# A macaron transformer block on eight cores: another order in the prologue, and FF 2's head with bias on GpSimd, LN3 in pairs and own x1 buffers

### Which function is being tuned?

```python
def ffn(x):                                   # x is layernormed
    gf = sigmoid(gelu(gelu(x.mean(tokens) @ gw1 + gb1) @ gw2 + gb2) @ gw3 + gb3)   # global net
    out = x
    for _ in range(3):                        # the coupling net, three cycles
        h = gelu(out @ w1 + b1); h = gelu(h @ w2 + b2); h = gelu(h @ w3 + b3)
        tf = sigmoid(h @ w4 + b4)             # one number per token
        out = out + (0.1 + ar * (0.7 * gf + 0.3 * tf - 0.5) * 2) * twist(out)
    return out
x = x + 0.5 * ffn(layernorm(x))
x = x + lora_proj(softmax_attention(lora_qkv(layernorm(x))))
x = x + 0.5 * ffn(layernorm(x))
```

### What does the change do?

- Prologue: six tiles instead of four are transposed on TensorE, one 1024-column PSUM place is moved, and the orders of the groups, the column sums and the nets are rewritten. The global net stands between the second and the third net. Two more x tiles are loaded ahead of the second layer's weights, and the global net's weights ahead of tiles 8 to 15.
- x1 gets five buffers instead of two; three rotate, tiles 14 and 15 have their own. GpSimd adds the projection's bias to x1.
- LN3 of tiles 12 to 15: the inverse deviation is worked out for two tiles at once on VectorE, and ScalarE applies it.
- FF 2's head: the global net stands between the first and the second net; its mean (`gm`) is split from its coefficients (`gc`). In the last part of attention the projection's two parts run four key tiles earlier.

```diff
 def tensor_order(f):
     if f == "f1":
-        yield from [("tp", 0), ("tp", 1), *uv(0, 0, 1, 2, 3, 4, 5, 6, 7), ("tp", 2), ("tp", 3)]
-        yield from net(0, 0, (uv(1, 0), uv(1, 1), uv(1, 2)))
-        yield from [*uv(1, 3, 4, 5), *(("gs", t) for t in range(4)), *uv(1, 6, 7)]
-        yield from net(1, 0, (uv(2, 0), uv(2, 1), uv(2, 2)))
-        yield from [*uv(2, 3, 4, 5), *(("gs", t) for t in range(4, 8)), *uv(2, 6, 7)]
-        yield from net(2, 0, ([("gs", 8), ("gs", 9)], [("gs", 10), ("gs", 11)], [("gs", t) for t in range(12, 16)]))
-        yield from [("gc",), *uv(3, 0, 1, 2, 3)]
+        yield from [("tp", 0), ("tp", 1), *uv(0, 0, 1, 2, 3, 4, 5, 6, 7), ("tp", 2), ("gs", 0), ("gs", 1), ("gs", 2),
+                    ("tp", 3), *uv(1, 0, 1, 2, 3), ("gs", 3), ("tp", 4), *uv(1, 4, 5), ("gs", 4), ("tp", 5),
+                    *uv(1, 6, 7), ("gs", 5)]
+        yield from net(0, 0, (uv(2, 0), uv(2, 1), [("gs", 6), ("gs", 7), *uv(2, 2)]))
+        yield from [*uv(2, 3, 4), ("gs", 8), ("gs", 9), *uv(2, 5)]
+        yield from net(1, 0, (uv(2, 6), uv(2, 7), [("gs", 10), ("gs", 11)]))
+        yield from [*(("gs", t) for t in range(12, 16)), ("gc",)]
+        yield from net(2, 0, (uv(3, 0), uv(3, 1), uv(3, 2, 3)))
...
     else:
...
-                    ("gs", 12), *uv(0, 5), ("proj", 28), ("proj", 29), ("gs", 13), *uv(0, 6), ("proj", 30),
-                    ("proj", 31), ("gs", 14), *uv(0, 7), *uv(1, 0, 1), ("gs", 15), *uv(1, 2, 3)]
-        yield from net(0, 0, (uv(1, 4), uv(1, 5), uv(1, 6, 7)))
-        yield from [*net(1, 0, (uv(2, 0), uv(2, 1), uv(2, 2))), ("gc",)]
+                    *uv(0, 5), ("proj", 28), ("proj", 29), ("gs", 12), *uv(0, 6), ("proj", 30), ("proj", 31), ("gs", 13),
+                    *uv(0, 7), *uv(1, 0, 1, 2), ("gs", 14), ("gs", 15)]
+        yield from net(0, 0, (uv(1, 3), uv(1, 4), [("gc",)]))
+        yield from uv(1, 5, 6, 7)
+        yield from net(1, 0, (uv(2, 0), uv(2, 1), uv(2, 2)))
...
 def scalar_order(f):
...
+        yield from [("g", 0, 0, 0), ("g", 0, 0, 1), ("v", 0, 0), ("ap3", 12), ("ap3", 13), ("v", 0, 1), ("ap3", 14),
+                    ("ap3", 15), ("g", 1, 0, 0)]
         yield from net(0, 0)
+        yield from [("gc",), ("g", 1, 0, 1), ("v", 1, 0), ("g", 0, 1, 0), ("g", 0, 1, 1), ("v", 1, 1)]
+        yield from [*net(1, 0), ("g", 2, 0, 0)]
...
 def vector_order(f):
...
-        yield from [("u", 0, 0), ("u", 0, 1), *(("proj", gi) for gi in range(24, 32)),
-                    ("u", 1, 0), ("u", 1, 1), ("gs", 11), ("gc",), ("z", 0, 1), ("u", 2, 0),
+        yield from [("u", 0, 0), ("u", 0, 1), *(("proj", gi) for gi in range(24, 28)), ("rs3", 12),
+                    *(("proj", gi) for gi in range(28, 32)), ("rs3", 14), ("u", 1, 0), ("gs", 11), ("gm",),
+                    ("u", 1, 1), ("gc",), ("z", 0, 1), ("u", 2, 0),
...
-    xr = [kb("xr%d" % i, [128, D], F32, 90 + 4 * i) for i in range(2)]
+    xr = [kb("xr%d" % i, [128, D], F32, o) for i, o in enumerate((90, 94, 102, 44, 48))]
...
-    NTP = 4
+    NTP = 6
...
-    TPB = (2048, 3072)
+    TPB = (2048, 1024)
...
+            elif what == "ap3":
+                t, = of
+                act.wait_ge(sem("f2rs"), t // 2 - 5)
+                act.wait_ge(sem("gs"), NT + t - 1)
+                wait_xt(act, t - 2, "f2")
+                act.activation(xn3[t % 2][:], xr[slot(t)][:], AF.Identity, bias=one(nmr, t), scale=one(rs, t)
+                               ).then_inc(sem("f2ap"), 1)
...
             elif what == "x2":
                 t, = of
                 sp_x2(sp, t)
-                if t + 2 < NT:
-                    load_x1(sp, t + 2)
...
     PARTS = {8: (0, 1, 2, 3), 12: (4, 5, 6, 7)}
+    PARTS_LAST = {4: (0, 1, 2, 3), 8: (4, 5, 6, 7)}
+
+    def slot(t):
+
+        return t % 3 if t < 14 else t - 11
...
     def dve_proj(dve, gi, o):
...
         if half == 0:
-            dve.wait_ge(sem("xr%d" % (t % 2)), 16 * (t // 2 + 1))
-            if t == 0:
-                dve.wait_ge(sem("BP"), 16)
-            dve.tensor_tensor(x[:], x[:], BP[:], ALU.add)
+            dve.wait_ge(sem("xb"), t + 1)
...
+        if half == 1 and t < 12:
             dve_rstd1(dve, mv, rs, t)
...
+    def pool_bias(pool, t):
+
+        pool.wait_ge(sem("xr%d" % slot(t)), 16 * (t // 3 + 1 if t < 14 else 1))
+        if t == 0:
+            pool.wait_ge(sem("BP"), 16)
+        pool.tensor_tensor(xr[slot(t)][:], xr[slot(t)][:], BP[:], ALU.add).then_inc(sem("xb"), 1)
...
-            load_xp(pool, 2)
-            load_xp(pool, 3)
+            for t in range(2, 6):
+                load_xp(pool, t)
             pool.dma_start(cut(wcn2[:]), rows(cw2)).then_inc(sem("w2"), 16)
-            load_xp(pool, 4)
-            load_xp(pool, 5)
             pool.dma_start(cut(wcn3[:]), rows(cw3)).then_inc(sem("w3"), 16)
-            for t in range(6, 12):
-                load_xp(pool, t)
+            load_xp(pool, 6)
+            load_xp(pool, 7)
             load_global_weights(pool, "f1")
-            for t in range(12, 16):
+            for t in range(8, 16):
                 load_xp(pool, t)
```

More of the change, by code:

```diff
@@ L169, in scalar_order @@
         yield from [("ap", 0), ("xe", 0), ("ap", 1), ("xe", 1), ("g", 0, 0, 0), ("g", 0, 0, 1), ("v", 0, 0), ("ap", 2),
-                    ("ap", 3), ("v", 0, 1), ("xe", 2), ("xe", 3)]
-        yield from net(0, 0)
[L172 to L187, removed]
+                    ("ap", 3), ("v", 0, 1), ("xe", 2), ("xe", 3), ("ap", 4), ("ap", 5), ("g", 1, 0, 0), ("xe", 4),
@@ new lines, in scalar_order @@
+                    ("g", 1, 0, 1), ("xe", 5), ("ap", 6), ("v", 1, 0), ("ap", 7), ("v", 1, 1), ("ap", 8)]
+        yield from net(0, 0, ([("ap", 9)], [("ap", 10)], [("g", 2, 0, 0)]))
+        yield from [("ap", 11), ("g", 2, 0, 1), ("v", 2, 0), ("ap", 12), ("ap", 13)]
+        yield from net(1, 0, ([("v", 2, 1)], [("ap", 14)], [("ap", 15)]))
+        yield "gc",
+        yield from net(2, 0, ([("g", 0, 1, 0)], [("g", 0, 1, 1)], [("g", 1, 1, 0), ("g", 1, 1, 1), ("g", 3, 0, 0)]))
+        yield from net(0, 1, ([("v", 3, 0)], [], [("g", 3, 0, 1)]))
@@ new lines, in scalar_order @@
+        yield from net(1, 1, ([("v", 3, 1)], [], [("g", 0, 2, 0), ("g", 0, 2, 1)]))
+        yield from [("g", 2, 1, 0), ("g", 2, 1, 1)]
+        yield from net(0, 2)
+    else:
+        yield from [("g", 0, 0, 0), ("g", 0, 0, 1), ("v", 0, 0), ("ap3", 12), ("ap3", 13), ("v", 0, 1), ("ap3", 14),
+                    ("ap3", 15), ("g", 1, 0, 0)]
+        yield from net(0, 0)
+        yield from [("gc",), ("g", 1, 0, 1), ("v", 1, 0), ("g", 0, 1, 0), ("g", 0, 1, 1), ("v", 1, 1)]
+        yield from [*net(1, 0), ("g", 2, 0, 0)]
@@ L216, in vector_order @@
     if f == "f1":
-        yield from [("st", 0), ("st", 1), ("rs", 0), ("neg", 0), ("neg", 1), ("u", 0, 0), ("st", 2), ("u", 0, 1), ("st", 3),
[4 rows of a table removed]
-    else:
-        yield from [("u", 0, 0), ("u", 0, 1), *(("proj", gi) for gi in range(24, 32)),
-                    ("u", 1, 0), ("u", 1, 1), ("gs", 11), ("gc",), ("z", 0, 1), ("u", 2, 0),
+        yield from [("st", 0), ("st", 1), ("rs", 0), ("neg", 0), ("neg", 1), ("u", 0, 0), ("u", 0, 1), ("st", 2),
[4 rows of a table added]
+    else:
+        yield from [("u", 0, 0), ("u", 0, 1), *(("proj", gi) for gi in range(24, 28)), ("rs3", 12),
+                    *(("proj", gi) for gi in range(28, 32)), ("rs3", 14), ("u", 1, 0), ("gs", 11), ("gm",),
+                    ("u", 1, 1), ("gc",), ("z", 0, 1), ("u", 2, 0),
                     ("z", 1, 1), ("u", 2, 1), ("z", 0, 2)]
@@ L245, in sync_order @@
     if f == "f1":
[L246 to L250, removed]
+        yield from [("h", 0, 0, 0), ("h", 0, 0, 1), ("h", 1, 0, 0), ("h", 1, 0, 1), ("xt", 6), ("xt", 7), ("xt", 8),
+                    ("h", 2, 0, 0), ("xt", 9), ("h", 2, 0, 1), *(("xt", t) for t in range(10, 16)), ("h", 0, 1, 0),
+                    ("h", 0, 1, 1), ("h", 1, 1, 0), ("h", 1, 1, 1), ("h", 3, 0, 0), ("h", 3, 0, 1), ("h", 0, 2, 0),
+                    ("h", 0, 2, 1), ("h", 2, 1, 0), ("h", 2, 1, 1)]
     else:
-        yield from [("x2", 12), ("x2", 13), ("h", 0, 0, 0), ("h", 0, 0, 1), ("x2", 14), ("x2", 15),
+        yield from [("h", 0, 0, 0), ("h", 0, 0, 1), ("x2", 12), ("x2", 13), ("x2", 14), ("x2", 15),
                     ("h", 1, 0, 0), ("h", 1, 0, 1)]
@@ L493, in pe_ffn @@
                 if t >= 2:
-                    pe.wait_ge(sem("xe"), t - 1)
+                    pe.wait_ge(sem("xe"), t)
                 for c in range(CH):
-                    o = TPB[t % 2] + c * TL
+                    o = TPB[t == 1] + c * TL
                     mm = pe.matmul(PS[0:128, o:o + TL], xnp[t % NXP][:, c * 128:(c + 1) * 128], ident[:],
@@ L629, in act_ffn @@
                 act.wait_ge(sem("tp"), t + 1)
-                act.activation(xt_tile(t), PS[0:128, TPB[t % 2]:TPB[t % 2] + D].rearrange("p (c t) -> p c t", c=CH), AF.Copy
+                act.activation(xt_tile(t), PS[0:128, TPB[t == 1]:TPB[t == 1] + D].rearrange("p (c t) -> p c t", c=CH), AF.Copy
```

(52 more changed lines are left out.)

### Where does the old version spend its time?

How to read it: one execution, slowest core, us unless ns; L and a number is a source line. 1 busy time by engine, 2 the same in 40 slices (tenths; PEclk the granted TensorE clock), 3 DMA queues, 4 the chain that set the end, 5 groups by cost and what they waited for, 6 DMA issues and landing times.

```text
span 1465.5 us, 23161 instructions; the slowest of 8 cores (1449.0 to 1465.5 us)
## 1 busy us (share of the span) xinstructions
PE 1231.7 (84%) x7814; PEld 566.1 (39%) x7814; DVE 785.6 (54%) x1499; ACT 888.2 (61%) x1143; POOL 76.7 (5%) x108
## 2 busy tenths in 40 slices
PE   4557579989968999988899999999999886999962
PEld 2234356655423333322223323333323343566651
DVE  4136378865523211155556666666666742576774
ACT  2234346655233222599999999999999222555541
POOL 2010001010110000000000000000000000011010
PEclk9787899989989999999999999999999997999996
DMA  9686236884672000300001132113111553357643
GB/s 184 153 102 144 44 71 123 157 162 79 131 158 58 1 1 1 144 1 1 1 30 36 37 65 67 43 37 65 37 37 37 96 120 80 66 116 156 133 120 110
DMA packets 184593, 117.42 MB, mean 80 GB/s; under 512 B 150416, under 2 KB 164496, under 8 KB 183968
## 3 DMA queue, kind: packets, MB, share of 16 engines
q1 hardware_dynamic: 158352, 59.80, 20.7%
q0 software_dynamic: 26128, 56.15, 16.7%
HBM read 68.79 MB, written 25.17 MB: 64 GB/s over the span
## 4 chain that ended last, share of the span: by engine, by line
PE 51%; ACT 22%; DMA 9%; issue 8%; DVE 5%; DVEq 3%; SPq 2%; ACTq 0%; POOL 0%; POOLq 0%
ACT PT L1214 18%; PE PS L556 11%; PE PS L536 10%; PE PS L971 7%; DMA f1hT<-f1hb 4%; PE PS L1162 4%; PE PS L985 4%; PE PS L1121 3%; PE PS L1181 3%; PE PS L569 3%; DMA f2hT<-f2hb 2%; PE PS L1189 2%; PE PS L975 1%; SPq L910 1%; PE PS L999 1%
## 5 line engine op out<-in xcount | busy, mean ns | idle before, releaser
L1214 ACT ACTIVATE PT<-PS,biasP 128x1024 bf16<-128x1024 f32 x512 | 521.0, 1166 | 15.8 <-PE PS L1162 15.8
L1162 PE MATMUL PS<-Q,K 64*128 64x512 bf16 x1024 | 200.9, 382 | 44.6 <-ACT PT L1214 40.7
L1181 PE MATMUL PS<-PT,vals 128*64 128x512 bf16 x1024 | 208.5, 404 | 0.4 <-ACT PT L1214 0.4
L556 PE MATMUL PS<-f1hT,wcn 128*128 128x256 bf16 x768 | 103.1, 300 | 67.5 <-DMA f1hT<-f1hb 67.4
L1162 PEld LDWEIGHTS PS<-Q,K 64*128 64x128 bf16 x1024 | 57.7, 92 | 177.6 <-issue 177.3
L556 PE MATMUL PS<-f2hT,wcn 128*128 128x256 bf16 x768 | 98.8, 293 | 27.0 <-DMA f2hT<-f2hb 26.6
L556 PEld LDWEIGHTS PS<-f1hT,wcn 128*128 128x128 bf16 x768 | 81.4, 107 | 88.5 <-issue 70.7
L1225 DVE RECIPROCAL rec<-rec 64x512 f32<-64x512 f32 x32 | 107.0, 3345 | 2.9
L1189 PE MATMUL PS<-PT,ones_c 128*32 128x512 bf16 x1024 | 102.5, 390 | 0.0
L1181 PEld LDWEIGHTS PS<-PT,vals 128*64 128x64 bf16 x1024 | 56.1, 106 | 116.9 <-issue 116.9
L556 PEld LDWEIGHTS PS<-f2hT,wcn 128*128 128x128 bf16 x768 | 79.7, 105 | 44.9 <-issue 28.4
(11 more groups left out here) (194 smaller groups left out, 1442.7 us busy)
## 6 DMA issues: line engine op xcount, KB each, us to landing
f1xl<-xs POOLq DMA_DIRECT2D x22, 512.0 KB, 6.9
x1d<-f1xl POOLq DMA_DIRECT2D x16, 512.0 KB, 7.1
xr<-x1d SPq DMA_DIRECT2D x16, 512.0 KB, 3.5
x2d<-xr SPq DMA_DIRECT2D x16, 512.0 KB, 3.1
f2xl<-x2d POOLq DMA_DIRECT2D x16, 512.0 KB, 4.8
y<-f2xl POOLq DMA_DIRECT2D x16, 512.0 KB, 3.2
wpf<-Wpj SPq DMA_DIRECT2D x4, 1024.0 KB, 9.6
f1wcn<-cw POOLq DMA_DIRECT2D x2, 1024.0 KB, 18.4
```

Of the source, the lines that this page charges most:

```text
L556: mm = pe.matmul(PS[0:128, o:o + SL], wcn2[:, kc * 512 + m * 128:kc * 512 + (m + 1) * 128], hT[f][k % 4][:, kc * SL:(kc + 1) * SL], start= ...
L1162: mm = pe.matmul(PS[0:128, s0 + 512 * h:s0 + 512 * h + QBL], KB[kt // 4][64 * h:64 * h + 64, ko:ko + 128], QB[qb][64 * h:64 * h + 64, p * ...
L1181: pe.matmul(PS[64 * h:64 * h + 64, o:o + QBL], vals[:, v:v + 64], PT[(g - 2) % 4][:, h * QBL:(h + 1) * QBL], start=(kt == 0), stop=(kt == ...
L1214: act.activation(PT[g % 4][:], PS[0:128, s0:s0 + 1024], AF.Exp, bias=biasP[:, p:p + 1], scale=0.125).then_inc(sem("t_exp"), 1)
```

### How fast was the old version?

| | us |
|---|---|
| median of 3 | 1463.83 (1463.2 to 1525.41) |
| the profiled execution | 1467.24 |
| its span (slowest core) | 1465.5; cores 1449.0 to 1465.5 |
| busy on that core | PE 1231.7, ACT 888.2, DVE 785.6, POOL 76.7 |

### Faster or slower?

Change in run time: -3.5%.

| | before | after |
|---|---|---|
| median, us | 1464.97 (1463.2 to 1525.41, 4 runs) | 1414.26 (1412.79 to 1506.31, 4 runs) |
| ratio to before, 95% interval | | 0.9654 (0.9632 to 0.9676) |
| the profiled execution, us | 1467.24 | 1413.31 |
| its span; the eight cores, us | 1465.5; 1449.0 to 1465.5 | 1411.7; 1401.0 to 1411.7 |
| first exp of attention, median of the cores, us | 600.1 | 565.1 |

What follows compares the result with a forecast made beforehand. With few tiles in flight, TensorE waits at FF 1's start and in FF 2's head; attention is held by ScalarE. Gains of 18 and 17 us sum to 35, of which 34 kept: 1430 us from about 1465, range 1411 to 1453.

Steps and rivals of the forecast that it cites:

- 18 us come from work moved into the first two gaps: FF 1's start: 13.8 and 10.4 us of matmul groups fill TensorE's waits for transposed inputs; about 18 us gained after later weights.
- The weights behind two more tiles take back 6 us: FF 1's start: the second layer's weights load behind two more tiles, estimated to take back about 6 us at 184 GB/s.
- Part may be lost at the global net: FF 1's start: the global net, now ahead of the third net, needs all applies; part of the gain may go, unsized.
- the strongest case against, that it stops TensorE until the last applies at 130 us: FF 1's global net: TensorE stops there until the last applies, no earlier than 130 us; part of a case ending near 1465 us.
- new work on ScalarE and GpSimd eats up the gain of FF 2: FF 2's nets: the new work delays them as much as the loads gain; part of the case ending near 1465 us.
- FF 2's head gives 17 us: FF 2's head: own x1 buffers and the earlier global net remove 13.0 us of waiting and 4 of 6.4 us at LN3.
- GpSimd's bias costs nothing in attention: Attention: ScalarE holds it, so adding the bias on GpSimd costs nothing there.

### Why was the prediction right, and where its size was off?

The forecast said 1430 us, 1411 to 1453, and a sum of 35 us of which it kept 34. Measured were 1414.3 us and 50.7 us: the direction and the range held, and the gain was half as large again. The range held by 3.3 us at its lower end, through its width and not through the sum inside it. The prologue's term was mis-sized: 18 us in the sum, 36.3 us measured.

The main cause of the measured gain is FF 1's prologue. With the prologue put back as before and FF 2's part kept, the kernel took 1448.9 us, a ratio of 0.9902; the prologue is therefore worth 36.3 us and FF 2's part 14.3 us. On the median core attention starts 35.0 us earlier, at 565.1 instead of 600.1 us.

- **18 us come from work moved into the first two gaps, wrong in size and in its mechanism.** The forecast counted only TensorE's own time: 13.8 us of matmul groups into a wait for the first net's input, 10.4 us into the wait for the second's, less 6 us for weights that load later. Made alone on the kernel before, the first move gave nothing (ratio 1.0013, 0.9994 to 1.0031), since the second net's input came no earlier and the wait ahead of it grew from 15.2 to 27.2 us. Both moves alone gave 6.4 us, since the second gap's groups then waited 15.5 us for tiles 4 and 5. With slice 1's groups put back behind the first net in the kernel after, ScalarE's work on that net with them, 13.2 us were lost. Here the filled gap was worth its work only where what ends the next gap came earlier as well.
- **What stood in its place.** Every engine runs its list in order, so TensorE's wait for one transposed input was also VectorE's (26.6 us at slice 1's u, with eleven tiles' statistics behind it) and ScalarE's (18.8 us at the first net, with twelve tiles' applies behind it). The change takes statistics, applies, column sums and two tiles' transposition out from behind the nets, and so the last LN1 apply comes at 97 instead of 130 us, and the global net at 100.0 instead of 132.8 us (101.1 instead of 129.1 us on the median core). Taken back one at a time, slice 1's groups cost 13.2 us, the global net's place 7.5 us, applies 6 to 15 on ScalarE 6.9 us, and the fifth and sixth tile on TensorE 5.7 us, each within 4 to 5 us. Slice 1's groups are the largest part by every measure. How the rest divides stays open: the parts overlap, and on the median core attention starts only 2.2 us later without the global net's place or the early applies. VectorE's list by itself was not tried: with the old one apply 8, ahead of the first net in ScalarE's list, would wait for statistics behind slice 2's u, which waits in turn for that net. SyncE's order of the transposes was not tried alone either.
- **The weights behind two more tiles take back 6 us, too large.** With the old order of the loads the kernel took 1411.7 us, a ratio of 0.9652 beside 0.9654; a gain of 6 us lies just outside what the intervals allow, and on the median core attention started 2.7 us earlier. The first net starts later (60.1 instead of 56.5 us) because slice 1's groups stand ahead of it, and with them there it waits for nothing.
- **Part may be lost at the global net, and the strongest case against, that it stops TensorE until the last applies at 130 us, wrong.** Both took the applies' time from the kernel before. They moved with the rest; TensorE waits 1.2 us at the global net itself, and what it gained there is still there at the first net of the steady part (154.8 instead of 187.6 us on the slowest cores) and at attention's first exp. That new work on ScalarE and GpSimd eats up the gain of FF 2 was wrong too: FF 2's part alone gave 14.3 us.
- **FF 2's head gives 17 us: the 13.0 us wait behind the global net and 4 of the 6.4 us at LN3, near in size, by other parts.** Alone it gave 14.3 us (10.5 to 18.2). The 13.0 us are gone and the waits for LN3's output fell by 3.8 us, as counted. But the sum of waits for transposed inputs fell only from 17.9 to 11.8 us: with the global net ahead of the second net, that net now waits 9.1 us for a transfer of 12.66 us. And the first net starts 43.0 us behind the last exp instead of 52.7 us, with one group fewer ahead of it; the third net, which the 13.0 us wait held, starts 80.0 us behind it instead of 94.2. So 9.7 us were gained ahead of the first net, where the forecast had 4, and 4.5 us from there to the third, where it had 13.0. That the sum came near is in part luck. Which part of FF 2's change gave what was not taken apart.
- **GpSimd's bias costs nothing in attention, right.** It took 2350 ns a tile on GpSimd where VectorE took 1224 ns, and attention kept its length (534.1 beside 534.9 us from first to last exp). The Trainium skill, GPSIMD Engine Reference, section Engine selection, says that an elementwise operation of two inputs is about twice as slow there as on VectorE. By these two durations, 1.92 times, the trace agrees.

### What carries over to other kernels?

When one engine waits, look at what the other engines' lists hold behind the same wait; their work is often what ends the next wait, and then it, too, has to be moved ahead. Moving one engine's work into a gap can give nothing until the others' lists follow: test such a change by taking single parts out of the finished one as well as by adding them to the old one. Read the time of a late event (here the last apply) as a result of the waits that are to go, not as a bound that stays.

### What did the runs show of the hardware?

- A transposing DMA of a 128x1024 bf16 tile landed 3.0 us after its issue at best and 27.0 us at worst in the same prologue (kernel after; the row is of the nets' inputs up to 215 us). The long ones fall where the page shows the DMA engines at nine tenths; over the 27.0 us of the longest the DMA share was 1.16. With the groups of slice 1 behind the first net and six tiles on TensorE, the two transposes for the second net landed in 3.1 us each, issued at 67 and 71 us, at a DMA share of 0.44.

```profile
DMA to landing us min/median/max: 3.0/3.3/27.0
```

- The waits also cost TensorE's clock. Over the stretches of the first net, the granted clock before and after (columns: stretch, length, PE, PEld, DVE, ACT and POOL busy with counts, PEclk, DMA share, GB/s):

```profile
56.50:62.80 6.30, 6.30 (x33) 4.46 (x34) 0.00 (x0) 0.84 (x2) 0.00 (x0) 0.54 0.35 56
```

```profile
60.00:63.70 3.70, 3.70 (x41) 3.31 (x39) 3.16 (x12) 3.70 (x4) 1.05 (x2) 1.00 1.09 231
```

The same 32 matmuls took 6.45 us at 0.54, close to the 1.2 GHz level, where TensorE had idled for 17 us, and 3.65 us at 1.00, 2.4 GHz, where it had worked: 2.8 us that the forecast had not counted. The Trainium skill, TensorE: Matmul & The Clock Gate, section What's actually happening, says that the slow clock is the idle state and that activity lifts it; these two rows agree.

Over the whole stretch up to the first net of the steady part, before and after (the same columns):

```profile
0.00:187.62 187.62, 106.32 (x722) 62.68 (x723) 69.67 (x221) 63.07 (x91) 20.52 (x32) 0.83 0.67 123
```

```profile
0.00:154.82 154.82, 102.29 (x730) 60.72 (x740) 76.46 (x227) 66.35 (x95) 20.63 (x32) 0.91 0.85 148
```

Of the 32.8 us between them TensorE's idle time is 28.8 (81.3 against 52.5 us) and its busy time 4.0: it does about the same work, with two more tiles transposed, at a granted clock of 0.91 instead of 0.83.
